# Moving the statistics of the first token groups to earlier slots, and the loads beside them, in an adaLN attention and FFN kernel

## The chip, the cores and the metric

The kernel runs on one core of a Trainium2 chip. The metric is the device time of one execution in microseconds. Engines are named as in the profile: PE is TensorE, DVE is VectorE, ACT is ScalarE, POOL is GpSimd, SP is SyncE (which here only issues transfers).

## The reference

The input x has 8 batches of 1024 tokens with 512 channels. The attention branch writes nothing but the first 16 tokens' rows of each batch, in the sense that matters here: `iter_out` is zero outside the first E = 16 positions, so for all other tokens the branch gives only its output bias.

```python
mod = (_silu(L0_c) @ L0_wmod).reshape(L0_c.shape[0], 6, 1, -1)
sa, ca, ga, sb, cb, gb = (mod[:, 0], ..., mod[:, 5])
h = _layernorm(x, axis=-1) * (1 + ca) + sa
x = x + ga * attn(h)                 # attn: 3 iterations on 16 tokens, then out @ Wo.T + bo
h = _layernorm(x, axis=-1) * (1 + cb) + sb
x = x + gb * ffn(h)                  # ffn: h and weight rounded to a 6-bit grid in blocks of 32,
return x                             #      then xd @ wd.T + bias
```

## The kernel before

**Tiling.** The 8192 tokens are 64 tiles of 128 tokens, in 16 groups of 4 tiles. Group g belongs to batch g // 2. A group is also worked on in two halves (h = 0, 1) of two tiles. Tile n = 4g + j.

**The way of a group.** SyncE loads it (`load_x`, X1 has 7 places). The constant row `ga * bo` of its batch is added: for groups 0 and 1 by GpSimd or VectorE, from group 2 on by an accumulating DMA of GpSimd's queue (`sum_by_dma`, 1 MB, semaphores `x_added`). Then ScalarE sums each tile (`sums`), sums its squared deviations and takes the root (`deviations`); VectorE makes factors of it (`scales`, semaphore `nm_done`, tile nmr); ScalarE applies them (`normalise`, writes U); GpSimd multiplies by 1 + cb and adds sb (`times_c`, `plus_sb`); VectorE finds the maxima of blocks, their scales, and rounds to the grid in 8-bit numbers (`maxima`, `block_scales`, `to_grid`); VectorE, for groups up to FILLING = 3, or GpSimd, for later ones, multiplies back (`from_grid`, writes DD).

**The way of a tile.** TensorE transposes it (`transposes(n)`); ScalarE writes its high part (`high_part(n)`, XH); VectorE the rest (`low_part(n)`, XL); TensorE multiplies (`product(n)`, 12 matmuls: XH with WH and WL, XL with WH) onto a bank that ScalarE has filled with the bias (`preset(n)`); VectorE multiplies by the gate (`times_gate`) and adds the tile (`add_tile(n)`, semaphore `o_done`); SyncE stores the group.

**The order.** No scheduler is at work. Each engine runs a loop `for q in range(64)` over slots; in slot q TensorE transposes tile q + 1 (from q = AHEAD on q + 2), multiplies tile q, and does the attention head's piece of this slot (`head_work(q)`). The head, 128 rows for all batches, has Wv, Wq (Wb) and Wk at slots 6 to 8 and three iterations from slot BEGIN = 9 on, PERIOD = 15 apart. Where the statistics stand is set by tables: NORMAL, DEVIATE and SUM give, for a group, the slots of its two halves; `halves(q, table, lead)` returns the halves due in slot q, from the table for the early groups and from the lead for the others. FIRST, SECOND and THIRD do so for VectorE's grid work on groups 1 to 3. On ScalarE a slot below AHEAD holds, in this order: `high_part(q + 1)`, from slot 4 on `head_work(q)`, `deviations`, `normalise`, `sums`, in slots below 4 `head_work(q)`, then `preset(q + 2)`. `high_part(n)` waits for the transposes, `preset(n)` for `o_done`, `sums` for `x_added`, `normalise` for `nm_done`.

**The transfers around.** SyncE's queue has, after the head's and the modulation's inputs, the broadcast rows of batch 1, then group 4's load, which waits for `x_added[2]` and for `rows_mm`; then the gate row of batch 1, Wb, Wv, group 5, Wk, group 6. The store of the gates to DRAM, which that gate row reads, is issued from ScalarE's queue in slot 0.

Of the kernel before, what the change touches and what calls it, by code (L numbers as in the profile page):

```python
# [24 lines left out]
V, GA, GBIAS, GB, C, SB = range(6)  # L25
# [2 lines left out]

HEAD_TURNED, HEAD_V, HEAD_Q, HEAD_K, ATT_TURNED, PROJECTED, LAST_TURNED, LAST_SUM = range(1, 9)

AHEAD = 12
UNTIL_LOADED = 9
BEGIN, PERIOD = 9, 15
AFTER = BEGIN + 2 * PERIOD + 12
# [3 lines left out]
def build(nc, x, xh, WqT, WkT, WvT, WoT, bo, lna, BDs, rows, columns, masks, w, bias, cT, wmod, ident, out):  # L38
    mod_dram = nc.dram_tensor("mod_scratch", (ROWS, B, D), F32, kind="Internal").ap()
# [3 lines left out]
    with ExitStack() as ctx:  # L43
# [40 lines left out]
        Wb = sb("Wb", [P, NC, D])  # L84
# [116 lines left out]
        def due(q, lead):  # L201
            g, r = divmod(q + lead, TILES)
            return g if r == 0 and 0 <= g < GROUPS else None
# [3 lines left out]
            return g // XSLOTS + (g % XSLOTS >= 2)  # L207


        NORMAL = {2: (4, 4), 3: (6, 6), 4: (8, 8), 5: (10, 11)}  # L210
        DEVIATE = {2: (3, 3), 3: (5, 5), 4: (7, 7), 5: (9, 9)}
        SUM = {2: (2, 2), 3: (4, 4), 4: (6, 6), 5: (8, 8)}

        def halves(q, early, lead):
            done = [(g, h) for g, slots in early.items() for h in range(2) if slots[h] == q]
            for h in range(2):
                g = due(q, lead - h)
                if g is not None and g > 5:
                    done.append((g, h))
            return done  # L220


        FILLING = 3
        FIRST, SECOND, THIRD = ({q + n: g for g, q in ((1, 1), (2, 5), (3, 7))} for n in range(3))

        def pass_of(q):
            i, o = divmod(q - BEGIN, PERIOD)
# [3 lines left out]
        def _(sp):  # L231
# [3 lines left out]
            def chunked(a):  # L235
                return a.rearrange("(k p) n -> p k n", p=P)
# [6 lines left out]
            def load_x(g):  # L243
                if g >= XSLOTS:
                    sp.wait_ge(stored[g % XSLOTS], 16 * (g // XSLOTS))
                sp.dma_start(X1[:, g % XSLOTS, :, :], xg[g]).then_inc(x_in[g % XSLOTS], 16)
# [26 lines left out]
            sp.wait_ge(cs_out, 32)  # L273
            mod_row(sb_bc[:, 1, :], 1, SB, sb_in[1])
            mod_row(c_bc[:, 1, :], 1, C, c_in[1])

            sp.wait_ge(x_added[2], 16)
            sp.wait_ge(rows_mm, 4)
            load_x(4)
            sp.wait_ge(gates_out, 16)  # L280
            mod_row(gb_bc[:, 1, :], 1, GB, gb_in[1])
            sp.dma_start(Wb[:], chunked(WqT)).then_inc(wq_in, 16)
            sp.wait_ge(mod_mm, 1)
            sp.dma_start(Wv[:], chunked(WvT)).then_inc(wv_in, 16)
            load_x(5)
            sp.wait_ge(mod_mm, 2)
            sp.dma_start(Wk[:], chunked(WkT)).then_inc(wk_in, 16)
            load_x(XSLOTS - 1)

            for t in range(GROUPS):  # L290
# [23 lines left out]
            g = GROUPS - 1  # L314
# [117 lines left out]
        def _(act):  # L432
# [161 lines left out]
            for h in range(2):  # L594
                deviations(1, h)

            for q in range(LAST):
                if q < AHEAD:
                    high_part(q + 1)
                    if q == 0:  # L600
                        normalise(1, 0)
                        copy_columns(1)
                        act.wait_ge(columns_cp, 2)
                        act.dma_start(mod_dram[GBIAS:GBIAS + 2].rearrange("w b d -> (w b) d"),
                                      column_rows[1]).then_inc(gates_out, 16)
                        normalise(1, 1)
                        act.wait_ge(gb_mm, 1)
                        A.copy(gb_bc[:, 0, :], ps[:, GB_BANK, :]).then_inc(gb_first, 1)
                    if q >= 4:
                        head_work(q)  # L610
                for g, h in halves(q, DEVIATE, 12):
                    deviations(g, h)
                if q < AHEAD:
                    for g, h in halves(q, NORMAL, 10):
                        normalise(g, h)
                for g, h in halves(q, SUM, 14):
                    sums(g, h)
                if q < 4:
                    head_work(q)
                if q >= AHEAD:  # L620
                    if q == AHEAD:
                        high_part(q + 1)
                    if q + 2 < LAST:
                        high_part(q + 2)
                    head_work(q)
                if 3 <= q + 2 < LAST:
                    if q == 1:
                        act.wait_ge(bias_in, 16)
                    preset(q + 2)
                if q >= AHEAD:  # L630
                    for g, h in halves(q, NORMAL, 10):
                        normalise(g, h)
# [283 lines left out]
        def _(dve):  # L916
# [140 lines left out]
            def chunked(bank):  # L1057
                return bank.rearrange("p (c r) -> p c r", c=NC)
# [231 lines left out]
            for q in range(LAST):  # L1290
# [8 lines left out]
                        scales(g)  # L1299
                if q == 3:  # L1300
                    head_work(q)
                if q in THIRD:
                    g = THIRD[q]
                    to_grid(g, 1)
                    from_grid(g, 1)
                if q in SECOND:
                    g = SECOND[q]
                    from_grid(g, 0)
                    maxima(g, 1)
                    block_scales(g, 1, 2)  # L1310
                if q in FIRST:
                    g = FIRST[q]
                    maxima(g, 0)
                    block_scales(g, 0, 1)
                    to_grid(g, 0)
# [61 lines left out]
```

## Time and profile before

| | |
|---|---|
| median of 3 runs | 346.05 us (345.19 to 346.48) |
| the profiled execution | 345.19 us, its span 343.3 us |
| PE busy | 306.3 us (89%) |
| DVE busy | 288.0 us (84%) |
| ACT busy | 239.7 us (70%) |
| POOL busy | 227.2 us (66%) |
| mean granted TensorE clock | 0.969 of full speed |

The shares are averages over three parts: the head start with the modulation and the weights (to about 48 us, where tile 1 begins), the fill, in which the pipeline of groups is built up (to about 133 us), and the rest, in which all slots look alike. A wait of one engine costs time only where it is the last to end.

### The profile page before, as it was taken

The page shows a single profiled execution, that of the slowest core. Times are in us where ns is not written, and L with a number is a line of the kernel's source. Part 1 is how long each engine was busy: PE and PEld are TensorE (multiplying, and loading weights), DVE is VectorE, ACT ScalarE, POOL GpSimd, SP SyncE. Part 2 cuts the span into 40 slices and gives each one's busy share as a digit, 9 for nine tenths or more (in the row PEclk, how much of TensorE's full clock was granted, in tenths as well). Part 3 has the DMA queues.
Part 4 walks back from the last instruction along what each step waited for, and adds up shares of the span by engine and source line. Part 5 has one row for each costly group of instructions (what it writes and reads, how often), then busy time and mean ns, then how long its engine had stood idle before and what let it go on. Part 6 is the DMA issues. An engine that isn't in the chain of part 4 may idle for free. (4 is left out here: it accounts for less than half of the span.)

```text
span 343.3 us, 6060 instructions
## 1 busy us (share of the span) xinstructions
PE 306.3 (89%) x2159; PEld 228.3 (67%) x2159; DVE 288.0 (84%) x512; ACT 239.7 (70%) x536; POOL 227.2 (66%) x122
## 2 busy tenths in 40 slices
PE   7779998669895979999999999998799998998993
PEld 5213556448792868678788867876587876666782
DVE  4678759939896789799999979999999799989763
ACT  3278836475859897979999899985989885322310
POOL 1349392557658594977999999696879876822100
PEclk9999999976997898999999999999999999999999
DMA  6999599996929946987598898967584495302033
GB/s 181 389 407 398 207 159 255 364 322 233 229 52 240 245 90 169 279 240 146 202 236 249 220 224 215 259 236 144 165 156 140 158 134 173 124 0 122 32 153 92
DMA packets 23971, 69.00 MB, mean 201 GB/s; under 512 B 2387, under 2 KB 2516, under 8 KB 19974
## 3 DMA queue, kind: packets, MB, share of 16 engines
q1 hardware_dynamic: 16304, 53.83, 45.4%
q0 software_dynamic: 7392, 14.68, 25.8%
q8 instruction: 17, 0.28, 0.3%
q10 hardware_dynamic: 246, 0.12, 0.2%
q14 instruction: 12, 0.10, 0.1%
HBM read 51.48 MB, written 17.14 MB: 200 GB/s over the span
## 5 line engine op out<-in xcount | busy, mean ns | idle before, releaser
L744 PE MATMUL ps<-WH,XH 128*128 128x512 f32 x256 | 107.8, 423 | 4.9 <-ACT XH L452 3.4
L377 POOL TENSOR_TENSOR U<-U,c_bc 128x1024 f32<-128x1024 f32 x31 | 75.3, 2428 | 45.7 <-ACT U L472 45.1
L744 PE MATMUL ps<-WL,XH 128*128 128x512 f32 x256 | 102.6, 403 | 0.0
L388 POOL TENSOR_TENSOR U<-U,sb_bc 128x1024 f32<-128x1024 f32 x31 | 74.1, 2391 | 2.5
L744 PE MATMUL ps<-WH,XL 128*128 128x512 f32 x256 | 70.6, 398 | 0.4 <-DVE XL L1194 0.4
L461 ACT COPY ps<-bias_bc 128x512 f32<-128x512 f32 x61 | 36.0, 590 | 37.3 <-DVE X L1259 37.2
L472 ACT ACTIVATE U<-X,nmr,rstd 128x512 f32<-128x512 f32 x64 | 48.3, 808 | 15.9 <-DVE nmr L1206 15.3
L1194 DVE TENSOR_TENSOR XL<-ps,XH 128x512 fp32r<-128x512 f32 x64 | 43.7, 682 | 18.2 <-ACT XH L452 18.1
L744 PEld LDWEIGHTS ps<-WH,XH 128*128 128x128 f32 x256 | 49.4, 193 | 14.1 <-ACT ps L461 3.3
L744 PEld LDWEIGHTS ps<-WH,XL 128*128 128x128 f32 x256 | 49.4, 193 | 12.2 <-DVE XL L1194 0.9
L744 PEld LDWEIGHTS ps<-WL,XH 128*128 128x128 f32 x256 | 49.6, 194 | 10.7 <-issue 1.7
L1253 DVE TENSOR_TENSOR ps<-ps,gb_bc 128x512 f32<-128x512 f32 x64 | 44.3, 692 | 14.8 <-PE ps L744 14.7
L364 POOL TENSOR_TENSOR DD<-Q,s 128x1024 f32<-128x1024 fp8e4 x24 | 46.1, 1922 | 9.1 <-DVE Q L1232 9.1
L452 ACT ACTIVATE XH<-ps 128x512 fp32r<-128x512 f32 x64 | 37.4, 586 | 18.2 <-PE ps L722 18.2
L722 PE MATMUL ps<-idf,DD 128*128 128x128 f32 x256 | 39.7, 279 | 11.6 <-DVE XL L1194 6.4
L496 ACT ACTIVATE unused<-X,negm 128x512 bf16<-128x512 f32 x64 | 45.6, 714 | 0.5
L722 PEld LDWEIGHTS ps<-idf,DD 128*128 128x128 f32 x256 | 30.2, 142 | 21.6 <-issue 8.6
L1259 DVE TENSOR_TENSOR X<-ps,X 128x512 f32<-128x512 f32 x64 | 43.6, 681 | 0.1
L485 ACT ACTIVATE unused<-X 128x512 bf16<-128x512 f32 x64 | 39.5, 620 | 1.3 <-POOL X L341 0.9
L1232 DVE TENSOR_TENSOR Q<-U,ps 128x1024 fp8e4<-128x1024 f32 x32 | 38.9, 1216 | 1.7 <-issue 0.4
L1213 DVE TENSOR_REDUCE amax<-U 128x32 f32<-128x1024 f32 x32 | 38.8, 1211 | 0.0
L354 POOL DMA_DIRECT2D X<-mod_scratch x14 | 18.1, 1295 | 11.5 <-DMA X<-in_x 6.3
(212 smaller groups left out, 352.4 us busy)
## 6 DMA issues: line engine op xcount, KB each, us to landing
X<-in_x SPq DMA_DIRECT2D x16, 1024.0 KB, 7.7
out<-X SPq DMA_DIRECT2D x15, 1024.0 KB, 5.1
X<-mod_scratch POOLq DMA_DIRECT2D x14, 1024.0 KB, 10.5
X<-in_wmod SPq DMA_DIRECT2D x2, 1024.0 KB, 12.4
sb_bc<-mod_scratch SPq DMA_DIRECT2D x7, 256.0 KB, 8.2
c_bc<-mod_scratch SPq DMA_DIRECT2D x7, 256.0 KB, 7.0
gb_bc<-mod_scratch SPq DMA_DIRECT2D x7, 256.0 KB, 6.4
msp<-mod_scratch SPq DMA_DIRECT2D x8, 160.0 KB, 10.1
```

The lines of the kernel that those rows point to most:

```text
L364: nc.gpsimd.tensor_tensor(blocks(DD[:, g % 2, HALF * h:HALF * (h + 1), :]), blocks(Q8[:, h]), s32[:, g % 2, h, :].unsqueeze(2).to_broadcas ...
L377: nc.gpsimd.tensor_tensor(a, a, spread(c_bc[:, b % 2, :]), ALU.mult).then_inc(u_done, 2 if g == 0 else 1)
L388: nc.gpsimd.tensor_tensor(a, a, spread(sb_bc[:, b % 2, :]), ALU.add).then_inc(h_done, 2 if g == 0 else 1)
L472: A.activation(U[:, g % 2, j, :], X1[:, g % XSLOTS, j, :], ACT.Identity, bias=nmr[:, g % 2, j:j + 1], scale=rstd[:, g % 2, j:j + 1]).then_ ...
L485: A.activation(unused[:, j % 2, :], X1[:, g % XSLOTS, j, :], ACT.Identity, accum_out=total[:, j:j + 1]).then_inc(sum_done, 1)
L496: A.activation(unused[:, j % 2, :], X1[:, g % XSLOTS, j, :], ACT.Square, bias=negm[:, g % 2, j:j + 1], accum_out=ss[:, j:j + 1]).then_inc( ...
L722: m = TR(ps[:, XT_BANK + n % 2, c * P:(c + 1) * P], DD[:, g % 2, j, c * P:(c + 1) * P], idf[:])
L744: return M(bank, a[:, k * P:(k + 1) * P], w[:, k, :], start=False, stop=last, skip_group_check=n >= 3)
L1194: TT(XL[:, n % 2, :], ps[:, XT_BANK + n % 2, :], XH[:, n % 3, :].bitcast(F32), ALU.subtract).then_inc(xl_done, 1)
L1232: TT(blocks(Q8[:, h]), blocks(U[:, g % 2, HALF * h:HALF * (h + 1), :]), wide(inv[:, h, :]), ALU.mult, saturate=False).then_inc(q_done, 1)
L1253: TT(bank, bank, gb_bc[:, b % 2, :], ALU.mult).then_inc(scaled, 1)
L1259: TT(a, ps[:, Y_BANKS[n % 3], :], a, ALU.add).then_inc(o_done, 1)
```

## The change

The computation is the same; only orders change. On ScalarE the tables put groups 2 to 4 earlier: sums of groups 2, 3, 4 in slots 1, 2, 4 (before: 2, 4, 6), deviations in 1, 3, 5 (before: 3, 5, 7), normalising in 2, 4, 7 (before: 4, 6, 8). Group 5 follows the lead of the later groups: sums in 6 and 7, deviations in 8 and 9, normalising in 10 and 11 as before. Within a slot `head_work` stands behind the statistics, and `normalise` ahead of them. VectorE's grid work on group 2 is one slot earlier (4 to 6), on group 3 one later (8 to 10); `scales` follows NORMAL. AHEAD goes from 12 to 14. SyncE's load of group 4 no longer waits for `x_added[2]`; Wb and group 5 stand right behind it; the store of the gates moves to SyncE's queue.

```diff
@@ -28,7 +28,7 @@
 
 HEAD_TURNED, HEAD_V, HEAD_Q, HEAD_K, ATT_TURNED, PROJECTED, LAST_TURNED, LAST_SUM = range(1, 9)
 
-AHEAD = 12
+AHEAD = 14
 UNTIL_LOADED = 9
 BEGIN, PERIOD = 9, 15
 AFTER = BEGIN + 2 * PERIOD + 12
@@ -207,21 +207,20 @@
             return g // XSLOTS + (g % XSLOTS >= 2)
 
 
-        NORMAL = {2: (4, 4), 3: (6, 6), 4: (8, 8), 5: (10, 11)}
-        DEVIATE = {2: (3, 3), 3: (5, 5), 4: (7, 7), 5: (9, 9)}
-        SUM = {2: (2, 2), 3: (4, 4), 4: (6, 6), 5: (8, 8)}
+        NORMAL = {2: (2, 2), 3: (4, 4), 4: (7, 7)}
+        DEVIATE = {2: (1, 1), 3: (3, 3), 4: (5, 5)}
+        SUM = {2: (1, 1), 3: (2, 2), 4: (4, 4)}
 
         def halves(q, early, lead):
             done = [(g, h) for g, slots in early.items() for h in range(2) if slots[h] == q]
             for h in range(2):
                 g = due(q, lead - h)
-                if g is not None and g > 5:
+                if g is not None and g > 4:
                     done.append((g, h))
             return done
 
 
         FILLING = 3
-        FIRST, SECOND, THIRD = ({q + n: g for g, q in ((1, 1), (2, 5), (3, 7))} for n in range(3))
 
         def pass_of(q):
             i, o = divmod(q - BEGIN, PERIOD)
@@ -273,18 +272,18 @@
             sp.wait_ge(cs_out, 32)
             mod_row(sb_bc[:, 1, :], 1, SB, sb_in[1])
             mod_row(c_bc[:, 1, :], 1, C, c_in[1])
-
-            sp.wait_ge(x_added[2], 16)
             sp.wait_ge(rows_mm, 4)
             load_x(4)
+            sp.dma_start(Wb[:], chunked(WqT)).then_inc(wq_in, 16)
+            load_x(5)
+            sp.wait_ge(columns_cp, 2)
+            sp.dma_start(mod_dram[GBIAS:GBIAS + 2].rearrange("w b d -> (w b) d"), column_rows[1]).then_inc(gates_out, 16)
+            sp.wait_ge(mod_mm, 1)
+            sp.dma_start(Wv[:], chunked(WvT)).then_inc(wv_in, 16)
+            sp.wait_ge(mod_mm, 2)
+            sp.dma_start(Wk[:], chunked(WkT)).then_inc(wk_in, 16)
             sp.wait_ge(gates_out, 16)
             mod_row(gb_bc[:, 1, :], 1, GB, gb_in[1])
-            sp.dma_start(Wb[:], chunked(WqT)).then_inc(wq_in, 16)
-            sp.wait_ge(mod_mm, 1)
-            sp.dma_start(Wv[:], chunked(WvT)).then_inc(wv_in, 16)
-            load_x(5)
-            sp.wait_ge(mod_mm, 2)
-            sp.dma_start(Wk[:], chunked(WkT)).then_inc(wk_in, 16)
             load_x(XSLOTS - 1)
 
             for t in range(GROUPS):
@@ -594,30 +593,27 @@
             for h in range(2):
                 deviations(1, h)
 
+            def statistics(q):
+                for g, h in halves(q, SUM, 14):
+                    sums(g, h)
+                for g, h in halves(q, DEVIATE, 12):
+                    deviations(g, h)
+
             for q in range(LAST):
                 if q < AHEAD:
                     high_part(q + 1)
                     if q == 0:
                         normalise(1, 0)
                         copy_columns(1)
-                        act.wait_ge(columns_cp, 2)
-                        act.dma_start(mod_dram[GBIAS:GBIAS + 2].rearrange("w b d -> (w b) d"),
-                                      column_rows[1]).then_inc(gates_out, 16)
                         normalise(1, 1)
                         act.wait_ge(gb_mm, 1)
                         A.copy(gb_bc[:, 0, :], ps[:, GB_BANK, :]).then_inc(gb_first, 1)
-                    if q >= 4:
-                        head_work(q)
-                for g, h in halves(q, DEVIATE, 12):
-                    deviations(g, h)
-                if q < AHEAD:
                     for g, h in halves(q, NORMAL, 10):
                         normalise(g, h)
-                for g, h in halves(q, SUM, 14):
-                    sums(g, h)
-                if q < 4:
+                    statistics(q)
                     head_work(q)
-                if q >= AHEAD:
+                else:
+                    statistics(q)
                     if q == AHEAD:
                         high_part(q + 1)
                     if q + 2 < LAST:
@@ -1299,17 +1295,15 @@
                         scales(g)
                 if q == 3:
                     head_work(q)
-                if q in THIRD:
-                    g = THIRD[q]
+                lead = 1 if q < 4 else 2
+                if (g := due(q, lead)) is not None and g <= FILLING:
                     to_grid(g, 1)
                     from_grid(g, 1)
-                if q in SECOND:
-                    g = SECOND[q]
+                if (g := due(q, lead + 1)) is not None and g <= FILLING:
                     from_grid(g, 0)
                     maxima(g, 1)
                     block_scales(g, 1, 2)
-                if q in FIRST:
-                    g = FIRST[q]
+                if (g := due(q, lead + 2)) is not None and g <= FILLING:
                     maxima(g, 0)
                     block_scales(g, 0, 1)
                     to_grid(g, 0)
```

ScalarE, from behind the copy of the gate row in slot 0, before (slots 1 to 3; L452 is `high_part`, L446 the head's `norm_std`, L461 `preset`, L485 `sums`, L491 to L500 `deviations`, L472 `normalise`):

```order
L452 ACTIVATE XH<-ps 128x512
L446 ACTIVATE st<-st 128x1
L461 COPY ps<-bias_bc 128x512
L452 ACTIVATE XH<-ps 128x512
L485 ACTIVATE unused,total<-X 128x512 x4
L461 COPY ps<-bias_bc 128x512
L452 ACTIVATE XH<-ps 128x512
L491 ACTIVATE negm<-total 128x4
L496 ACTIVATE unused,ss<-X,negm 128x512 x4
L500 ACTIVATE sd<-ss,eps 128x4
L446 ACTIVATE st<-st 128x1
L461 COPY ps<-bias_bc 128x512
```

The same place in the changed kernel, where these lines are L451, L445, L460, L484, L490 to L499 and L471:

```order
L451 ACTIVATE XH<-ps 128x512
L484 ACTIVATE unused,total<-X 128x512 x4
L490 ACTIVATE negm<-total 128x4
L495 ACTIVATE unused,ss<-X,negm 128x512 x4
L499 ACTIVATE sd<-ss,eps 128x4
L445 ACTIVATE st<-st 128x1
L460 COPY ps<-bias_bc 128x512
L451 ACTIVATE XH<-ps 128x512
L471 ACTIVATE U<-X,nmr,rstd 128x512 x4
L484 ACTIVATE unused,total<-X 128x512 x4
L460 COPY ps<-bias_bc 128x512
L451 ACTIVATE XH<-ps 128x512
```

`sums` and `deviations` of group 2 stand ahead of the first `preset`, `normalise` of group 2 and `sums` of group 3 ahead of the second.

ScalarE in slot 10 and around it, before (L505 to L508 copy the head's queries and keys for the first iteration):

```order
L461 COPY ps<-bias_bc 128x512
L452 ACTIVATE XH<-ps 128x512
L505 ACTIVATE early<-ps,aux 128x512
L506 ACTIVATE sq<-ps,aux 128x512
L508 ACTIVATE sq<-ps 128x512
L472 ACTIVATE U<-X,nmr,rstd 128x512 x2
L485 ACTIVATE unused,total<-X 128x512 x2
L461 COPY ps<-bias_bc 128x512
```

The same slot in the changed kernel, where these lines are L504 to L507:

```order
L460 COPY ps<-bias_bc 128x512
L451 ACTIVATE XH<-ps 128x512
L471 ACTIVATE U<-X,nmr,rstd 128x512 x2
L484 ACTIVATE unused,total<-X 128x512 x2
L504 ACTIVATE early<-ps,aux 128x512
L505 ACTIVATE sq<-ps,aux 128x512
L507 ACTIVATE sq<-ps 128x512
L460 COPY ps<-bias_bc 128x512
```

The copies are now behind half a `normalise` and half a `sums`.

SyncE from the load of group 4 on, before (X is X1, the groups' places; early, late and Wb take the head's weights):

```order
L246 DMA X<-in_x 128x2048 [waits rows_mm,x_added2]
L233 DMA gb_bc<-mod_scratch 128x512 [waits gates_out]
L282 DMA Wb<-in_WqT 128x4x512
L284 DMA early<-in_WvT 128x4x512 [waits mod_mm]
L246 DMA X<-in_x 128x2048
L287 DMA late<-in_WkT 128x4x512 [waits mod_mm]
L246 DMA X<-in_x 128x2048
```

And in the changed kernel:

```order
L245 DMA X<-in_x 128x2048 [waits rows_mm]
L277 DMA Wb<-in_WqT 128x4x512
L245 DMA X<-in_x 128x2048
L280 DMA mod_scratch<-msp 16x512 [waits columns_cp]
L282 DMA early<-in_WvT 128x4x512 [waits mod_mm]
L284 DMA late<-in_WkT 128x4x512 [waits mod_mm]
L232 DMA gb_bc<-mod_scratch 128x512 [waits gates_out]
L245 DMA X<-in_x 128x2048
```

Group 4, Wb and group 5 come ahead of all waits but that for `rows_mm`, and the store of the gates is in this queue.

## Rows read from the trace of the kernel before

**Rows 1.** Busy time of each engine by stretch: start:end, length, busy, PEclk, DMA.

```profile
60.00:90.00 30.00, 22.11 (x102) 17.61 (x101) 23.37 (x42) 18.37 (x44) 16.67 (x15) 0.83 0.95 304
180.00:210.00 30.00, 30.00 (x273) 23.67 (x272) 26.87 (x51) 27.62 (x65) 29.26 (x15) 1.00 0.87 232
240.00:270.00 30.00, 27.36 (x262) 22.08 (x261) 26.86 (x49) 27.60 (x65) 25.00 (x12) 1.00 0.53 133
```

**Rows 2.** Waits from 28 to 130 us: who, for whom, us in total, times, longest.

```profile
POOL U L377 <- ACT U L472: 21.0, 5, 7.5
DVE XL L1194 <- ACT XH L452: 18.1, 8, 5.9
ACT U L472 <- DVE nmr L1206: 13.4, 3, 5.1
```

**Rows 3.** Timeline of TensorE: start, us, instruction, idle before and its releaser.

```profile
58.06 0.63 PE L722 MATMUL ps<-idf,DD 128*128 128x128 f32 x4 [1.21 <-DVE DD L1241]
...
77.51 0.76 PE L744 MATMUL ps<-WH,XH 128*128 128x512 f32 x1 [3.13 <-ACT XH L452]
...
109.31 2.04 PE L787 MATMUL ps<-early,BD 128*128 128x512 f32 x2 [4.25 <-ACT early L546]
...
126.59 0.66 PE L722 MATMUL ps<-idf,DD 128*128 128x128 f32 x4 [1.88 <-DVE XL L1194]
...
133.33 0.48 PE L744 MATMUL ps<-WH,XH 128*128 128x512 f32 x1
```

**Rows 4.** DMA issues at 40.66, 47.53 and 60.03: KB each, us to landing.

```profile
X<-mod_scratch POOLq DMA_DIRECT2D x1, 1024.0 KB, 9.4
...
X<-mod_scratch POOLq DMA_DIRECT2D x1, 1024.0 KB, 12.9
...
X<-mod_scratch POOLq DMA_DIRECT2D x1, 1024.0 KB, 16.4
```

**Rows 5.** Timeline of ScalarE, slots 1 to 3.

```profile
54.28 0.59 ACT L461 COPY ps<-bias_bc 128x512 f32<-128x512 f32 x1 [5.13 <-DVE X L1259]
...
54.80 0.59 ACT L452 ACTIVATE XH<-ps 128x512 fp32r<-128x512 f32 x1
...
55.29 0.62 ACT L485 ACTIVATE unused<-X 128x512 bf16<-128x512 f32 x1
...
57.74 0.58 ACT L461 COPY ps<-bias_bc 128x512 f32<-128x512 f32 x1
...
59.28 0.20 ACT L491 ACTIVATE negm<-total 128x4 f32<-128x4 f32 x1
...
62.94 0.20 ACT L446 ACTIVATE st<-st 128x1 f32<-128x1 f32 x1 [0.17 <-DVE st L1063]
```

**Rows 6.** Timeline of VectorE, slots 2 and 3.

```profile
56.70 1.21 DVE L1241 TENSOR_TENSOR DD<-Q,ps 128x1024 f32<-128x1024 fp8e4 x1
...
57.83 1.21 DVE L1213 TENSOR_REDUCE amax<-U 128x32 f32<-128x1024 f32 x1
...
59.58 0.15 DVE L1067 RECIPROCAL st<-st 128x1 f32<-128x1 f32 x1
...
62.83 0.69 DVE L1253 TENSOR_TENSOR ps<-ps,gb_bc 128x512 f32<-128x512 f32 x1
...
66.27 1.21 DVE L1232 TENSOR_TENSOR Q<-U,ps 128x1024 fp8e4<-128x1024 f32 x1
...
68.72 0.69 DVE L1253 TENSOR_TENSOR ps<-ps,gb_bc 128x512 f32<-128x512 f32 x1
```

**Rows 7.** Timeline of ScalarE, slot 4.

```profile
70.98 2.93 ACT L472 ACTIVATE U<-X,nmr,rstd 128x512 f32<-128x512 f32 x4 [5.13 <-DVE nmr L1206]
...
76.78 0.58 ACT L452 ACTIVATE XH<-ps 128x512 fp32r<-128x512 f32 x1
```

**Rows 8.** Timeline of ScalarE, slot 10.

```profile
114.83 0.68 ACT L505 ACTIVATE early<-ps,aux 128x512 f32<-128x512 f32 x1
115.40 0.69 ACT L506 ACTIVATE sq<-ps,aux 128x512 f32<-128x512 f32 x1
```


## The prediction

> **What bounds the kernel now.** I read the busy times in stretches of 30 us first. From 180 to 210 us TensorE is busy all of the time at the full clock. From 60 to 90 us it is busy 22.1 of 30 us at a mean granted clock of 0.83 [rows 1]. So the late part is nearly full (from 240 to 270 us 27.4 of 30 us [rows 1]), and the fill (tiles 0 to 13, 48 to 133 us) has room. Every edit of this change lies in the fill. What it gains or loses there should reach the end, because behind it TensorE has little room to catch up.
>
> Then I read who waits for whom between 28 and 130 us [rows 2]. VectorE waits 18.1 us for high parts of ScalarE (XH), ScalarE 13.4 us for `scales` on VectorE (nmr), GpSimd 21.0 us for normalised groups on ScalarE (U). The two engines wait in turn for each other, each in strict program order. What a move does is therefore a question of what stands ahead of `high_part`, not of busy shares. TensorE's own waits in the fill are short: 1.21 us before tile 4's transposes, 3.13 us before tile 6's product, 4.25 us before the first iteration of the head [rows 3].
>
> **The transfers.** SyncE now issues the loads of group 4, Wb and group 5 as soon as `rows_mm` reaches 4, at about 32 us; in the old kernel it held back group 4 until the bias sum of group 2 (`sum_by_dma(2)`, an accumulating DMA of GpSimd) had landed. That sum was issued at 40.66 us and landed after 9.4 us, at 50.1, with almost nothing beside it. The sum of group 3, issued at 47.53, took 12.9 us with loads beside its second half; the sum of group 4, issued when loads were queued without a gap, took 16.4 us [rows 4]. In the changed kernel some 4 MB of loads stand beside sum 2. It can land at 50.1 (no contention) to 57.1 us (as sum 4). I take the mean of the two shared rows, 14.7 us, so T = 55.4 us: it is shared from its start, but the loads are not behind each other for as long as around sum 4. Both ends stay in the range.
>
> The Trainium skill ("DMA: Bandwidth & Descriptors", section "Queues, rings and completion order") says that each DMA engine takes turns between the queues it has work for, a packet at a time; that both shared rows are longer than the one alone agrees with it. By equal turns throughout, the sum would take twice its time alone, 18.8 us, which makes T = 59.5 and the result some 4 us later than my sum: the third rival below.
>
> The weights were early enough before and are so now. The wait that GpSimd had for group 4 goes, but GpSimd was waiting for ScalarE after it anyway. The store of the gates moves from ScalarE's queue to SyncE's, behind 3 MB; its reader, the gate row of batch 1, is wanted at tile 8. I cost these at nothing.
>
> **ScalarE, slots 1 and 2.** Before, slot 1 was `high_part(2)`, `norm_std(0)`, `preset(3)`; then 5.13 us of waiting until VectorE had added tile 0; then `high_part(3)` at 54.80 to 55.4, and only then `sums(2)` [rows 5]. Now `sums(2)` and `deviations(2)` stand ahead of `preset(3)`. Their lengths are 57.74 - 55.29 = 2.45 and 3.5 us (59.28 to the end of the last root, 62.8) [rows 5]. With `norm_std` 0.2, `preset` 0.5 and `high_part` 0.5, `high_part(3)` ends at T + 7.15 = 62.6 instead of 55.4. The old 5.13 us hide part of it: with data at hand at 49.1 the end would be 56.2. So the wait for the sum is the larger price.
>
> VectorE then, from 62.6: `low_part(3)`, `add_tile(1)` 0.6 each, `scales(2)` 0.35 (new here), `from_grid(1,0)` 1.15: TensorE gets tile 4 at 65.3 instead of 58.06 [rows 3]. Then the second half's maxima and scales 1.75 (57.83 to 59.58) and the head's normalisation 3.25 (59.58 to 62.83) [rows 6]: 70.3, and `times_gate` 70.9.
>
> ScalarE: `normalise(2)` waits for `scales(2)` at 64.2, takes 2.9 [rows 7] to 67.1; `sums(3)` 69.5; `preset`, `high_part(4)` 70.5 (before: 59.4). Slot 3: `deviations(3)` now stands ahead of `norm_std(1)`, which is done at 74.2. Before, `deviations(2)` stood there, and VectorE had work to 64.6. Now VectorE is through with tile 2 at 71.7 and waits 2.5 us. Head 1.65 (62.83 to 66.27 less 1.8 for `times_gate`, `low_part`, `add_tile`), `to_grid(1,1)` and `from_grid(1,1)` 2.45 [rows 6]: 78.3, against 68.7.
>
> **Slots 4 to 9.** `times_gate`, `low_part`, `add_tile` and `scales(3)`: 80.45. ScalarE: `normalise(3)` 83.35, `sums(4)` 85.8, `high_part(6)` 86.8, against 77.4 [rows 7]: tile 6's product is 9.4 us late. Here is the bottom. Because group 3 is already normalised, and `normalise(4)` is moved from slot 8 to 7 and group 2's grid work one slot forward, the stretch from there to the head's first iteration gets shorter. VectorE has, without a gap, 1.2 (tile 4), 2.9 (group 2), 2.8 (bias rows, four operations on one partition), 1.8 (tile 5), 2.45, 1.6 (masks), 2.15 (tile 6, `scales(4)`): 86.8 + 14.9 = 101.7. Then ScalarE `normalise(4)` 2.9, half a `sums(5)` 1.2, the copy of vT 1.0: 106.8. TensorE: keys of the head 3.6, transposes 0.4, product 2.8 (twelve matmuls at the full clock, as behind 133.33): the first iteration starts at 113.6 instead of 109.31 [rows 3], +4.3. The 4.25 us wait for kT is gone.
>
> **Slots 10 to 14.** `head_work` of ScalarE now stands behind `normalise(5,0)` and half of `sums(6)`. `scales(5)` comes at 120.6 on VectorE; 1.45 and 1.2 later, at 123.25, ScalarE begins the copies of the queries (0.68 and 0.69 [rows 8]), which TensorE needs at 121.1. It waits 3.4 us. Tile 11's product is 7.7 us late. Part comes back: the old kernel waited 1.88 us before tile 15's transposes [rows 3] and ran tile 13 behind them at the lower clock. Tile 14's product begins at 136.9 instead of 133.33 [rows 3]: **+3.6 us**. All figures behind 62.6 move with T nearly one for one: -1.7 at T = 50.1, +1.8 at 53.6, +5.3 at 57.1. AHEAD = 14 itself only has TensorE transpose one tile ahead instead of two in slots 12 and 13; it removes a wait for XL and costs no work.
>
> From tile 14 on the orders are the same, and TensorE has little idle time there [rows 1], so I carry the shift through whole. The profiled execution took 345.19 us with a span of 343.3; 345.2 + 3.6 = 348.8. The median of the runs is 0.9 above that execution: 349.7.
>
> **Rivals.**
> First, the sum is hardly disturbed (T near 50): 346.05 - 1.7 = 344.4. For it: group 3's sum lost only 3.5 us to three queued loads. Against it: sum 4.
> Second, on the other side: ScalarE's work done early pays off whole. Place: slots 4 to 9. Mechanism: GpSimd gets groups 2 and 3 some 7 us earlier, and neither VectorE nor ScalarE waits for the other again; the 3.13 and 4.25 us waits of TensorE [rows 3] and half of the time at the lower clock go, with nothing in their place, about 9 us: 337 to 342. It decides if T is below 52 and ScalarE's 13.4 us of waits for nmr [rows 2] shrink to a few. Against it: in my laying out, `normalise` still waits for `scales` in each slot, since it stands in the same slot as before.
> Third, the fall is larger: T = 57 or later, sum 3 at 70, and a stretch at the lower clock (1.2 GHz instead of 2.4; a product then takes some 4.4 us instead of 2.8) on the path behind the new waits: +7 to +9, 354.
> Fourth, the shift is real at tile 14 and taken back later, in TensorE's last waits: 346.5.
>
> **Chances.** Forecast 0.50; first rival 0.16, second 0.10, third 0.14, fourth 0.10. Over 0.5% is what a measurement of this kernel can tell from no change: 1.7 us. Faster takes the second rival and a third of the first: 0.15. Same takes the rest of the first, most of the fourth and the low edge of the forecast: 0.21. Slower: 0.64. For 8 in 10 the range runs from 344.0 to 354.5.
>
> **What would show it.** The landing of sum 2 (52 to 57 us) and ScalarE's wait for it before `sums(2)`; tile 4's transposes at 65, tile 6's product at 87; the head's first iteration at 114 with no wait for kT; a new wait of TensorE of 3 us for sq at tile 10 to 11; tile 14 at 137. If tile 6's product begins before 80, the forecast is wrong from its start. If it begins at 87 and the end is not later, the step "carried through whole" is.

## The result, and the profile after

The changed kernel takes 354.27 us (median of 4 runs, 352.62 to 356.31), against 345.62 us (344.97 to 346.48) for the kernel before in the same comparison: a ratio of 1.026, 95% interval 1.0205 to 1.0317. The direction was right and the time lies inside the range, 0.23 us below its upper end, but the loss is 8.65 us where 3.65 was forecast. Executions of one kernel fall into a faster and a slower group: medians are of all of them, ratios of the faster ones alone.

The page of the changed kernel, its first parts:

```profile
span 351.6 us, 6059 instructions
...
PE 309.6 (88%) x2159; PEld 231.3 (66%) x2159; DVE 287.6 (82%) x512; ACT 239.8 (68%) x536; POOL 227.1 (65%) x122
...
PEclk9999989686999859999999999999999999999998
```

The span is 351.6 us, 8.3 more than before, with nearly the same busy times (PE 309.6 against 306.3 us): nothing was added but waiting, and 3 us of matrix work at the lower clock. The PEclk row gives TensorE's granted clock in 40 equal slices, in tenths of full speed. The same row of the kernel before:

```profile
PEclk9999999976997898999999999999999999999999
```

Both dips of the old row are deeper here: 6, 8, 6 instead of 7, 6, and behind it 8, 5 instead of 7, 8.

Busy time by stretch, as in [rows 1]: start:end, length, then PE, PEld (TensorE's weight loads), DVE, ACT and POOL with their numbers of instructions, the granted clock, the DMA engines' share and GB/s.

```profile
60.00:90.00 30.00, 19.61 (x67) 15.49 (x68) 23.79 (x42) 22.62 (x57) 19.45 (x9) 0.72 0.81 218
116.00:120.00 4.00, 1.89 (x9) 1.21 (x7) 3.97 (x8) 0.00 (x0) 0.00 (x0) 1.00 1.04 319
120.00:130.40 10.40, 6.26 (x21) 5.49 (x22) 5.50 (x10) 8.20 (x18) 5.95 (x3) 0.51 0.40 74
...
180.00:210.00 30.00, 30.00 (x246) 24.07 (x245) 28.73 (x53) 27.39 (x66) 29.14 (x15) 1.00 0.91 236
```

From 60 to 90 us the granted clock is 0.72 instead of 0.83. From 120 to 130.4 us it is 0.51 (0.87 in the kernel before), that is 1.2 GHz for nearly all of it, behind a stretch in which TensorE was busy 1.89 of 4 us. From 180 us on TensorE is full, as before.

Waits from 28 to 130 us, as in [rows 2]:

```profile
POOL U L376 <- ACT U L471: 35.1, 6, 9.6
DVE XL L1190 <- ACT XH L451: 25.9, 6, 7.6
ACT U L471 <- DVE nmr L1202: 11.1, 3, 5.5
...
PE ps L718 <- DVE DD L1237: 9.5, 2, 7.7
ACT unused L484 <- DMA X<-mod_scratch: 6.8, 1, 6.8
...
PE ps L794 <- ACT sq L505: 6.3, 1, 6.3
...
ACT U L471 <- DVE Q L1228: 4.4, 1, 4.4
```

VectorE waits for high parts 25.9 us instead of 18.1, and its longest such wait is 7.6. ScalarE's wait for nmr went down only from 13.4 to 11.1, and most of the 4.4 us that are put down to VectorE's Q were a wait for `scales` as well, so it hardly shrank. Three waits are new: ScalarE for the bias sum, 6.8 us, TensorE for the head's squared queries (sq), 6.3 us, and ScalarE for Q, 4.4 us.

TensorE's timeline at the places of [rows 3]: tile 4's transposes, tile 6's product, the head's first iteration, its second piece, the products of tiles 11 and 14.

```profile
64.33 1.09 PE L718 MATMUL ps<-idf,DD 128*128 128x128 f32 x4 [7.65 <-DVE DD L1237]
...
85.94 0.76 PE L740 MATMUL ps<-WH,XH 128*128 128x512 f32 x1 [2.34 <-ACT XH L451]
...
112.47 1.10 PE L783 MATMUL ps<-early,BD 128*128 128x512 f32 x2 [0.31 <-ACT early L545]
...
124.14 1.87 PE L794 MATMUL ps<-col,sq 128*128 128x4 f32 x8 [6.25 <-ACT sq L505]
...
126.61 0.78 PE L740 MATMUL ps<-WH,XH 128*128 128x512 f32 x1
...
139.90 0.48 PE L740 MATMUL ps<-WH,XH 128*128 128x512 f32 x1
```

This execution reached tile 1 1.76 us sooner than the one of before (its product starts at 47.64 instead of 49.40). The start differs between executions of nearly every kernel below, by -1.9 to +1.3 us, also where nothing ahead of it was changed, so I compare places by their time since tile 1's product. That gives this table, in us later than the kernel before (each column the difference of two timeline rows, less the difference at tile 1; the end is that of the span):

| | tile 4's transposes | tile 6's product | head, first iteration | its second piece | tile 11 | tile 14 | end |
|---|---|---|---|---|---|---|---|
| forecast | 7.2 | 9.4 | 4.3 | | 7.7 | 3.6 | 3.6 |
| changed kernel | 8.0 | 10.2 | 4.9 | 9.1 | 10.3 | 8.3 | 10.1 |
| e1, old loads | 2.6 | 4.8 | -0.5 | 3.6 | 4.9 | 2.1 | 3.7 |
| e3, head first | 8.7 | 10.9 | 3.9 | 1.5 | 1.5 | 4.8 | 6.3 |
| e4, group 3 early | 8.4 | 10.6 | 5.3 | 7.7 | 9.0 | 6.5 | 8.5 |
| f1, these three | 2.6 | 4.7 | -3.1 | -5.3 | -5.3 | -4.8 | -2.4 |
| h2, e1 and e3 | 2.3 | 4.4 | -3.2 | -5.4 | -5.4 | -3.0 | 0.2 |
| h3, f1 with other tables | 0.3 | 3.8 | 3.6 | 1.2 | 1.3 | 0.2 | 3.4 |
| h4, loads alone | 0.0 | 0.0 | 0.0 | -0.6 | -0.6 | -0.6 | 1.2 |
| f3, AHEAD = 12 | 8.0 | 10.2 | 4.9 | 9.0 | 10.3 | 8.0 | 9.6 |
| f2, slot 10 filled | 8.5 | 10.7 | 5.4 | 9.5 | 9.6 | 6.3 | 12.0 |

ScalarE's timeline in slots 1 and 2, as in [rows 5], and the landing of sum 2, issued at 38.90, as in [rows 4]:

```profile
46.70 0.60 ACT L451 ACTIVATE XH<-ps 128x512 fp32r<-128x512 f32 x1
54.12 0.63 ACT L484 ACTIVATE unused<-X 128x512 bf16<-128x512 f32 x1 [6.82 <-DMA X<-mod_scratch]
...
60.72 0.58 ACT L451 ACTIVATE XH<-ps 128x512 fp32r<-128x512 f32 x1
63.07 2.93 ACT L471 ACTIVATE U<-X,nmr,rstd 128x512 f32<-128x512 f32 x4 [1.77 <-DVE nmr L1202]
```

```profile
X<-mod_scratch POOLq DMA_DIRECT2D x1, 1024.0 KB, 15.2
```

After `high_part(2)` ScalarE stands 6.82 us for the sum, which takes 15.2 us; the forecast had taken 14.7.

ScalarE in slot 10, and VectorE beside it:

```profile
115.22 0.60 ACT L451 ACTIVATE XH<-ps 128x512 fp32r<-128x512 f32 x1 [1.72 <-PE ps L718]
120.20 1.52 ACT L471 ACTIVATE U<-X,nmr,rstd 128x512 f32<-128x512 f32 x2 [4.38 <-DVE Q L1228]
...
122.85 0.67 ACT L504 ACTIVATE early<-ps,aux 128x512 f32<-128x512 f32 x1
```

```profile
118.81 0.16 DVE L1202 TENSOR_TENSOR nmr<-negm,ps 128x4 f32<-128x4 f32 x1
118.89 1.22 DVE L1228 TENSOR_TENSOR Q<-U,ps 128x1024 fp8e4<-128x1024 f32 x1
```

`scales(5)` is done at 119.0, but `normalise(5,0)` starts at 120.20, and its releaser is VectorE's Q: `to_grid(3,1)`, which reads the place in U that group 5 is to overwrite (`normalise` waits for `q_done`). The change moved that step from slot 9 to slot 10, behind `scales(5)`. The copies of the queries follow at 122.85.

### The profile page after: what moved, and what is told of

Same layout as the page of the kernel before. It is cut to its first block and busy times, and to the rows that moved or that the text cites. A ratio compares the mean times of both kernels' runs of the same rounds, so it can differ in the third digit from the quotient of the medians.

```text
span 351.6 us, 6059 instructions
## 1 busy us (share of the span) xinstructions
PE 309.6 (88%) x2159; PEld 231.3 (66%) x2159; DVE 287.6 (82%) x512; ACT 239.8 (68%) x536; POOL 227.1 (65%) x122
## 5 line engine op out<-in xcount | busy, mean ns | idle before, releaser
L740 PE MATMUL ps<-WH,XH 128*128 128x512 f32 x256 | 110.7, 434 | 3.2 <-ACT XH L451 2.6
L740 PE MATMUL ps<-WL,XH 128*128 128x512 f32 x256 | 105.1, 412 | 0.0
L740 PEld LDWEIGHTS ps<-WH,XH 128*128 128x128 f32 x256 | 50.9, 199 | 13.8 <-ACT ps L460 2.6
L471 ACT ACTIVATE U<-X,nmr,rstd 128x512 f32<-128x512 f32 x64 | 48.3, 806 | 16.1 <-DVE nmr L1202 11.7
L460 ACT COPY ps<-bias_bc 128x512 f32<-128x512 f32 x61 | 36.0, 590 | 33.1 <-DVE X L1255 33.0
L740 PEld LDWEIGHTS ps<-WL,XH 128*128 128x128 f32 x256 | 51.2, 200 | 10.3 <-issue 0.8
L451 ACT ACTIVATE XH<-ps 128x512 fp32r<-128x512 f32 x64 | 37.4, 586 | 23.7 <-PE ps L718 23.7
L718 PE MATMUL ps<-idf,DD 128*128 128x128 f32 x256 | 40.5, 283 | 14.4 <-DVE DD L1237 9.5
L718 PEld LDWEIGHTS ps<-idf,DD 128*128 128x128 f32 x256 | 31.0, 145 | 23.7 <-issue 12.5
L484 ACT ACTIVATE unused<-X 128x512 bf16<-128x512 f32 x64 | 39.5, 619 | 7.8 <-DMA X<-mod_scratch 6.8
L353 POOL DMA_DIRECT2D X<-mod_scratch x14 | 18.1, 1290 | 5.1 <-DMA mod_scratch<-msp 5.1
(212 smaller groups left out, 348.5 us busy)
```

The lines of the kernel that those rows point to most:

```text
L471: A.activation(U[:, g % 2, j, :], X1[:, g % XSLOTS, j, :], ACT.Identity, bias=nmr[:, g % 2, j:j + 1], scale=rstd[:, g % 2, j:j + 1]).then_ ...
L484: A.activation(unused[:, j % 2, :], X1[:, g % XSLOTS, j, :], ACT.Identity, accum_out=total[:, j:j + 1]).then_inc(sum_done, 1)
L718: m = TR(ps[:, XT_BANK + n % 2, c * P:(c + 1) * P], DD[:, g % 2, j, c * P:(c + 1) * P], idf[:])
L740: return M(bank, a[:, k * P:(k + 1) * P], w[:, k, :], start=False, stop=last, skip_group_check=n >= 3)
```

## The experiments

**Does the delayed sum cost what was forecast, and does it cost it alone?** e1 puts SyncE's queue and the store of the gates back into the changed kernel.

```diff
+            sp.wait_ge(x_added[2], 16)
             sp.wait_ge(rows_mm, 4)
             load_x(4)
+            sp.wait_ge(gates_out, 16)
+            mod_row(gb_bc[:, 1, :], 1, GB, gb_in[1])
             sp.dma_start(Wb[:], chunked(WqT)).then_inc(wq_in, 16)
...
```

> The changed kernel with SyncE's queue and the store of the gates as they were before (group 4's load held until sum 2 has landed); ScalarE, VectorE and TensorE stay as changed. Theory 'the delayed sum': sum 2 lands about 9.5 us after its issue instead of 15.2, ScalarE's wait of 6.82 us before the first sums falls to 1 to 2 us, tile 4's transposes come 5 us sooner, and most of it reaches the end: 349 to 350.5 us. Rival 'ScalarE's order alone': the sum was only one of two things late, the rest of the fill is bound by VectorE and ScalarE in turn, and the end moves by less than 1.5 us: 353 to 354.

Measured: 348.85 us (6 runs, 348.27 to 349.66), ratio to the kernel before 1.0126 (1.0096 to 1.0156). The sum landed after

```profile
X<-mod_scratch POOLq DMA_DIRECT2D x1, 1024.0 KB, 9.6
```

and tile 4's transposes came 5.4 us sooner than in the changed kernel. The median is 5.4 us lower too, 0.15 us below the expected 349 to 350.5, and ScalarE's wait for the sum is 1.42 us instead of 6.82. The shift goes through nearly one for one.

h4 (and e2 before it, the same kernel, whose four times, from 341.15 to 348.03 us, gave no interval) is the opposite: the old kernel with the new SyncE queue alone.

> The old kernel with the new SyncE queue alone. Theory 'the delayed sum': sum 2 lands 15 us after its issue here too, but ScalarE reads it in slot 2, at 55 us, so it waits at most 1 us: 345 to 347 us. Rival 'the loads hurt by themselves' (sum 3, the weights or the stores late): 348.5 or more.

> The old kernel with the new SyncE queue alone, again, for its interval. Theory 'the delayed sum': no price in the fill, 345 to 346.5, within 0.5% of the kernel before. Rival: over 347.

Measured: e2 346.88 us, no verdict; h4 345.47 us (12 runs), ratio 1.0015 (0.9992 to 1.0039). Here too the sum takes 15.1 us. ScalarE's timeline:

```profile
53.95 0.59 ACT L461 COPY ps<-bias_bc 128x512 f32<-128x512 f32 x1 [5.14 <-DVE X L1256]
54.48 0.59 ACT L452 ACTIVATE XH<-ps 128x512 fp32r<-128x512 f32 x1
55.29 0.63 ACT L485 ACTIVATE unused<-X 128x512 bf16<-128x512 f32 x1 [0.22 <-DMA X<-mod_scratch]
```

`preset(3)` and `high_part(3)` stand ahead of `sums(2)`, and ScalarE waits 0.22 us for the sum. So the loads alone cost nothing, the sums' place alone 2.6 us at tile 4 (e1), and both together 8.0. The price is in their meeting.

**Slot 10.** e3 puts `head_work` ahead of `normalise` and the statistics again, from slot 4 on.

```diff
                     high_part(q + 1)
+                    if q >= 4:
+                        head_work(q)
                     for g, h in halves(q, NORMAL, 10):
                         normalise(g, h)
                     statistics(q)
-                    head_work(q)
+                    if q < 4:
+                        head_work(q)
```

> The changed kernel with head_work ahead of normalise and the statistics again, from slot 4 on. Theory 'slot 10': the wait of 6.25 us for the copies of the queries falls to about 1 us, the stretch at the lower clock behind it goes, tile 11's product comes 4 to 7 us sooner, and 3 to 6 us of it reach the end: 348.5 to 351. Rival 'VectorE and ScalarE would have kept TensorE waiting right behind it': under 1.5 us, 353 to 354.

Measured: 349.99 us (4 runs), ratio 1.0131 (1.0077 to 1.0185); 4.3 us faster than the changed kernel. TensorE:

```profile
117.92 0.95 PE L797 MATMUL ps<-col,sq 128*128 128x4 f32 x8
...
125.11 0.47 PE L743 MATMUL ps<-WH,XH 128*128 128x512 f32 x1 [2.56 <-ACT XH L451]
```

The wait for sq is gone (no idle time is shown before 117.92), and tile 11 is 8.8 us sooner. Of these 3.6 are left at tile 14: behind it TensorE now waits for high parts, 2.56 us once. The time is in the expected range of 348.5 to 351, and the rival had a part of it: some of the gain was taken back by the other engines.

e4 puts group 3's grid work back into slots 7 to 9.

```diff
-                lead = 1 if q < 4 else 2
+                lead = 1 if q < 4 else 2 if q < 7 else 3
```

> The changed kernel with VectorE's grid work on group 3 in slots 7 to 9 again, as before, instead of 8 to 10. Theory 'normalise(5) waits for to_grid(3,1)': the wait of 1.2 us behind scales(5) goes, VectorE's idle 5.7 us in slot 8 takes the work, the copies of the queries come 1.5 to 3 us sooner: 351 to 353. Rival 'VectorE's room is used up in slot 7 and high parts come no sooner': no change, 354.

Measured: 352.58 us (4 runs), ratio 1.0198 (1.0141 to 1.0255); 1.7 us faster than the changed kernel, 1.8 at tile 14. The intervals of the two overlap, so this price rests on the places in the trace more than on the times: the second piece comes 1.3 us sooner there (9.1 and 7.7). And in e4 the wait of `normalise(5,0)` ends with nmr, no longer with Q:

```profile
118.74 1.52 ACT L471 ACTIVATE U<-X,nmr,rstd 128x512 f32<-128x512 f32 x2 [2.67 <-DVE nmr L1202]
```

**Do the prices add, and what is the rest worth?**

> The changed kernel with SyncE's queue put back and head_work ahead of the statistics, but group 3's grid work still in slots 8 to 10. If the prices add: 354.3 - 5.4 - 4.3 = 344.6. If group 3's lateness weighs more once the other two are gone: 345.5 to 347; if less: 343.

> The changed kernel with three things put back at once: SyncE's queue with the store of the gates, head_work ahead of the statistics, group 3's grid work in slots 7 to 9. What is left of the change is the earlier slots of groups 2 to 4 on ScalarE, group 2's grid work in slots 4 to 6, and AHEAD = 14. If the three prices add (5.4, 4.3 and 1.7 us in the runs that undid one each), it ends at 343 us, faster than the kernel before. Rival: they overlap (an early shift is absorbed by a later wait), and the earlier statistics cost something of their own, since high_part(3) waits 2.3 us for them: 345 to 348.

Measured: h2 344.71 us (10 runs), ratio 0.9958 (0.9927 to 0.9988); f1 342.79 us (10 runs, 345.25 before), ratio 0.9904 (0.9865 to 0.9943). The sums of single prices had given 344.6 and 342.9. These are differences of medians from several comparisons. Reckoned by the ratios instead, the sums would be 0.04% and 0.67% faster than the kernel before, and measured are 0.42% and 0.96%. So the prices add to about 1 us, which is what the intervals allow. And f1, which keeps the earlier slots of groups 2 to 4, group 2's grid work one slot forward and AHEAD = 14, is faster than both kernels, by 2.5 us against before. TensorE in f1:

```profile
60.66 0.63 PE L724 MATMUL ps<-idf,DD 128*128 128x128 f32 x4 [2.17 <-DVE DD L1243]
...
82.28 0.47 PE L746 MATMUL ps<-WH,XH 128*128 128x512 f32 x1 [3.14 <-ACT XH L451]
...
106.30 1.13 PE L789 MATMUL ps<-early,BD 128*128 128x512 f32 x2 [0.71 <-DVE early L1167]
...
111.58 0.95 PE L800 MATMUL ps<-col,sq 128*128 128x4 f32 x8
...
128.61 0.47 PE L746 MATMUL ps<-WH,XH 128*128 128x512 f32 x1
```

Up to tile 6 it is still late (2.6 and 4.7 us), from the head on early: the waits of 4.25 and 1.88 us [rows 3] are not there. What is left of the change does pay: between tile 6's product and the head's first iteration f1 gains 7.8 us on the kernel before (4.7 late to 3.1 early). Which of its parts (the tables, group 2's grid work, the order within a slot, AHEAD) brings how much I did not separate; h3, next, changes the tables and loses the gain. Of the 4.8 us at tile 14, 2.4 are lost again by tile 22 in the traced execution; the last section shows where.

h3 tried to have both, by moving group 2's statistics behind `high_part(3)`:

```diff
-        NORMAL = {2: (2, 2), 3: (4, 4), 4: (7, 7)}
-        DEVIATE = {2: (1, 1), 3: (3, 3), 4: (5, 5)}
-        SUM = {2: (1, 1), 3: (2, 2), 4: (4, 4)}
+        NORMAL = {2: (3, 3), 3: (5, 5), 4: (7, 7)}
+        DEVIATE = {2: (2, 2), 3: (4, 4), 4: (6, 6)}
+        SUM = {2: (2, 2), 3: (3, 3), 4: (5, 5)}
```

(and `deviations` ahead of `sums` from slot 4 on, since both use one tile of totals)

> f1 with the tables changed so that sums(2) and deviations(2) stand in slot 2 behind high_part(3), normalise(2) in slot 3, and groups 3 and 4 in slots 3 to 5 and 5 to 7. Theory 'no statistic ahead of the first high parts': high_part(3) comes at the time of the kernel before instead of 2.2 us later, and the shift at tile 14 stays at -4 to -6: 341 to 343. Rival: slot 2 is now the long one, high_part(4) comes as late as in f1, and the end is that of f1 or 1 us later: 343 to 344.

Measured: 348.40 us (4 runs), ratio 1.0089 (1.0054 to 1.0124). My theory fell. `high_part(3)` and `high_part(4)` of its ScalarE:

```profile
54.47 0.59 ACT L451 ACTIVATE XH<-ps 128x512 fp32r<-128x512 f32 x1
...
61.47 0.58 ACT L451 ACTIVATE XH<-ps 128x512 fp32r<-128x512 f32 x1
```

`high_part(3)` is at the old time, but 7 us pass to `high_part(4)`, with 6 us of statistics between them, and the early gain of groups 3 and 4 is gone: the head's first iteration is 3.6 us late, where f1 is 3.1 early. Then 3.2 us more are lost between tiles 30 and 50; what of that belongs to the tables I did not separate.

f3 sets AHEAD back to 12.

> The changed kernel with AHEAD = 12. Theory of the prediction: AHEAD costs nothing; it takes away a wait for XL in slots 12 and 13. With 12 again that wait is back after the late tile 11 or is hidden by it: 354 to 356. Rival 'AHEAD = 14 is part of the loss' (two more slots of ScalarE in the order with normalise ahead of preset): 351 to 353.

Measured: 354.78 us (4 runs), ratio 1.0281 (1.022 to 1.0343): no change beyond the noise against 354.27. AHEAD is no part of the loss that these runs can tell.

**What does the clock cost?** f2 fills TensorE's wait of slot 10 with 24 matmuls of ones, whose results nobody reads (the trace has each as two records):

```diff
                 elif o == 1:
+                    if i == 0:
+                        pe.wait_ge(xl_done, 11)
+                        for _ in range(24):
+                            M(ps[:, XT_BANK, 0:P], ones[:], ones[:], start=True, stop=True)
                     pe.wait_ge(qc_cp, 2 * i + 2)
```

> The changed kernel with 24 matmuls of ones on a free bank of PSUM in TensorE's wait of slot 10 (they add no result that is read). The wait stays as long, but TensorE is not idle in it. Theory 'the clock has a price of its own': no stretch at 1.2 GHz around 120 to 130 us, the head's small matmuls take 0.95 instead of 1.87 us and tile 11's product 2.8 instead of 4.5, and the end is 1.5 to 3 us earlier: 351.5 to 353. Rival 'tiles 12 and 13 are bound by ScalarE and VectorE anyway': the clock is restored and the end stays within 1 us, 354.

Its TensorE, and the stretch of 120 to 130.4 us:

```profile
118.12 5.52 PE L795 MATMUL ps<-ones 128*128 128x128 f32 x48
124.54 1.05 PE L798 MATMUL ps<-col,sq 128*128 128x4 f32 x8 [0.90 <-ACT sq L505]
```

```profile
120.00:130.40 10.40, 9.50 (x67) 8.54 (x66) 6.76 (x11) 9.08 (x20) 6.86 (x3) 1.00 0.47 91
```

The clock stays at 1.00, the head's eight small matmuls take 1.05 us instead of 1.87, and although sq comes 0.4 us later than in the changed kernel, tile 14 comes 2.0 us sooner: the clock's own price in slots 10 and 11 is about 2.4 us. The part of the expectation on the clock came true. The one on the time missed: the kernel takes 357.63 us (4 runs), ratio 1.0403 (1.0327 to 1.0479), where 351.5 to 353 was expected. Between tile 50 and the end of the traced execution it loses 4.0 us.

g1 does the same to the kernel before, with 7, 12 and 16 such matmuls ahead of tile 6's transposes, its product and the head's first iteration.

> The kernel before with matmuls of ones (7, 12 and 16 of them, results never read) in TensorE's waits before tile 6's transposes, before tile 6's product and before the head's first iteration. Theory 'the clock has a price': the stretches at 1.2 GHz at 69 to 83 and 107 to 114 us go or shrink, the matrix work behind the last wait (4.0 us at the lower clock) takes 2.1, and the end is 1 to 3 us earlier than the kernel before. Rival: everything there is bound by the other engines: within 0.5 us; or the filler itself is late for the data: 1 us slower.

Measured: 347.84 us (10 runs), ratio 1.0057 (1.0009 to 1.0106). The filler before tile 6 was itself late (tile 6's product +3.7 us: TensorE began it only when the bank's `preset` had come), but VectorE and ScalarE caught up; at tile 14 it is 2.5 us ahead, and at the end 3.2 behind. Again 4.0 us go behind tile 50. They do not seem to go in every execution: the traced one took 349.68 us, and four of the ten took 344.40 to 345.87. TensorE in the third iteration, in the kernel before:

```profile
282.52 1.29 PE L826 MATMUL ps<-late,sq 32*32 32x32 f32 x128
...
290.06 0.39 PE L744 MATMUL ps<-WH,XH 128*128 128x512 f32 x1 [1.53 <-issue]
```

and in g1, with the stretch around it:

```profile
282.93 0.94 PE L835 MATMUL ps<-late,sq 32*32 32x32 f32 x86
287.12 0.84 PE L835 MATMUL ps<-late,sq 32*32 32x32 f32 x42 [3.26 <-issue]
```

```profile
286.00:293.00 7.00, 5.88 (x56) 4.92 (x57) 5.62 (x10) 2.81 (x5) 6.03 (x3) 0.53 0.31 126
```

The releaser "issue" stands for time in which the engine waited for nothing that the profile shows. This wait is 3.26 us instead of 1.53, in the middle of the 128 small matmuls instead of in a product behind them, and the clock is 0.53 for the 7 us. h1 asks whether the number of added instructions or their load decides, with 24 one-column matmuls in the kernel before:

```diff
                     pe.wait_ge(q_ready, i + 1)
+                    if i == 0:
+                        for _ in range(24):
+                            M(bb[:, 0:1], ones[:], ones[:, 0:1], start=True, stop=True)
                     pe.wait_ge(kT_ready, i + 1)
```

> The kernel before with 24 matmuls of one column (results never read) in TensorE's wait before the head's first iteration. They are too short to keep TensorE busy. In the two runs with filler, TensorE stood for 3.3 and 3.6 us with the releaser 'issue' in the middle of the third iteration's small matmuls (before: 1.5 us behind them), and a stretch at 1.2 GHz followed; both lost 4 us there. Theory 'the place of the issue wait goes by the number of instructions ahead of it': it appears here too, and the end is 3 to 4.5 us later than before: 348 to 350. Rival 'it was the matrix load of the filler': the wait stays where it was, 345 to 346.

Measured: 354.14 us (4 runs), ratio 1.0257 (1.022 to 1.0293). The expected 348 to 350 was missed, since the 24 matmuls took 9.1 us and so themselves cost 5.4 us at the first iteration (4.0 at tile 14). The rest is as the first theory has it: the wait stands again among the small matmuls,

```profile
292.66 0.53 PE L829 MATMUL ps<-late,sq 32*32 32x32 f32 x21 [3.95 <-issue]
```

and 4.3 us are lost between tile 50 and the end. In three kernels with more matmuls ahead of it, of two kinds, the wait is in the same place, and no other trace has one of this length there. That the number of instructions moves it is the likely reading, but not shown: what feeds TensorE's instructions there no view tells.

## Why the prediction was right or wrong

**The transfers: right.** Sum 2 took 15.2 us (14.7 taken), shared with the loads of group 4, Wb and group 5, and it was ScalarE that stood for it. The Trainium skill ("DMA: Bandwidth & Descriptors", section "Queues, rings and completion order") has each DMA engine take turns between its queues, a packet at a time. 15.2 us against 9.6 alone (e1) agrees with such sharing; the doubling to 18.8 us, which the prediction worked out as one case of it, did not come. That the weights, the gates' store and the load of group 4 cost nothing by themselves: h4 agrees (1.0015). "The wait for the sum is the larger price" agrees with the table: 5.4 of 8.0 us at tile 4 go with the loads (e1), 2.6 stay.

**Slots 1 to 9: right to about 1 us.** Tile 4's transposes +8.0 (7.2), tile 6's product +10.2 (9.4), the head's first iteration +4.9 (4.3). The wait for kT is down from 4.25 to 0.31 us, as foretold.

**Slots 10 to 14: this step failed.** The forecast had "It waits 3.4 us" and "Part comes back", from +7.7 at tile 11 to +3.6 at tile 14. It was +10.3 and +8.3, 4.7 us more at tile 14. The forecast had these slots give back 0.7 us net (from +4.3 to +3.6); they cost 3.4 (from +4.9 to +8.3). Three parts of it:
- `normalise(5,0)` was laid behind `scales(5)` alone. It also waits for `to_grid(3,1)`, which the change puts behind `scales(5)` in the same slot: 1.2 us. The diff and the semaphore were both there to read; I had not followed who waits for group 3's step. The copies were ready 1.4 us later than forecast.
- The wait of TensorE was 6.25 us, not 3.4. About half of the difference are the late copies. The other half is that TensorE came to the wait sooner: the head's first iteration ran at the full clock (112.47 to 114.5) where I had priced it from the old row, 4 us at the lower clock. This second half costs nothing by itself, but it made the standing longer.
- In that standing (117.9 to 124.1 us) the clock fell: it was 1.2 GHz from 120.05 to 130.3. The second piece and tile 12's transposes took 2.5 us instead of 1.2, tile 11's product with the transposes behind it 4.9 instead of 3.2: 3.0 us on the path. f2 took the clock's part away and got 2.4 us back at tile 14. The forecast had this only in the third rival, not in its own sum, though the old trace had such a stretch at each of its two longest waits in the fill (76.5 to 83.3 us at the one of 3.13 us, 107.2 to 114.0 at the one of 4.25).

**Carried through whole: right.** From tile 16 to 40 every tile is late by the same amount to 0.2 us. Then the profiled execution loses 1.6 us more at 253 us, where a 2.5 us wait for sq in the third iteration (there before as well) was followed by a stretch at 1.2 GHz that the old trace does not have. I had not thought of late falls of the clock. The wait is the same in both:

```profile
244.53 1.05 PE L798 MATMUL ps<-col,sq 128*128 128x4 f32 x8 [2.54 <-ACT sq L506]
```

```profile
251.30 1.05 PE L794 MATMUL ps<-col,sq 128*128 128x4 f32 x8 [2.53 <-ACT sq L505]
```

Such a fall near 250 us stands in the traces of all the variants but f1, and not in that of the kernel before. h4 has it too, 1.6 us between tiles 40 and 42, and its times agree with the kernel before. So this part of the table's last column most likely belongs to the one traced execution of the kernel before and not to the change: by the medians the 8.3 us of tile 14 arrive as 8.65.

**The rivals.** The third (354 us) named the measured time, but by T at 57 or later and sum 3 at 70 as well as by the clock; T was 55.9 on the old trace's scale, so only its last part was true. The first (the sum hardly disturbed) is excluded by the 15.2. The second, that early statistics pay, was weighted 0.10 and is half true: f1 shows that what is left of the change is worth 2.5 us, once the three costs beside it are gone. In my laying out I had found no gain in them, since `normalise` waits for `scales` in its slot; the gain comes in slots 7 to 10.

The loss in one line, by the runs: +5.4 (loads under an earlier sum), +4.3 (the head behind the statistics), +1.7 (group 3's grid work later), -2.5 (the rest), together +8.9 against 8.65 measured, each to about 1 us. The clock's 2.4 us of slots 10 and 11 are inside the second and third of these.

## What to carry to other kernels

When a load is moved ahead, ask what reads the transfer that it will share the DMA engines with, and in which slot: here the same queue cost nothing with the reader a slot later and 5.4 us with it a slot sooner. When a step changes its slot, follow every semaphore it signals, also the one that only frees a buffer, to the engine that waits for it. And price a long wait of TensorE together with the stretch at the lower clock that goes with it, from the rows of the same trace in which such a wait stands.

## What the runs showed of the hardware that was not expected

Keeping the clock up with idle matmuls was not free here even where it worked. In f2 the clock held (1.00 instead of 0.51), and tile 14 came 2.0 us sooner in f2 and 2.5 in g1. But in the traces of all three kernels with extra matmuls TensorE stood for 3.3 to 4.0 us ("issue") among the third iteration's small matmuls, where the kernels that they were made from have 0.6 and 1.5 us behind them. A stretch at 1.2 GHz went with it, and 4.0 to 4.3 us were lost there, nearly two hundred microseconds behind the edit. g1's fastest executions can hardly have had it.

Shorter waits of this kind, 1.0 to 1.7 us, also stand among the first iteration's small matmuls in five kernels without extra ones (the changed kernel, e4, f1, h2, h4). f1's is the longest:

```profile
157.91 0.38 PE L828 MATMUL ps<-late,sq 32*32 32x32 f32 x21 [1.66 <-issue]
```

The clock fell behind it as well (1.2 GHz from 159.4 to 162.8 us), which is where f1 loses 2.4 of the 4.8 us that it had at tile 14.

And 24 matmuls of one column took 9.1 us in h1, where 24 of 128 columns took 5.5 us in f2. The width made no difference at the full clock: in both a record began every 0.11 us. But in h1 the clock fell at 106.8 us, 1.5 us into them, and from there one began only every 0.21 us.
